# A DLRM tower on one core: a lighter first block, lookups in quarters, and the layers of the last block but one moved to the end

**Profiler page.** The page is one execution under the profiler, slowest core; times in us unless marked ns, Lnnn a source line. Parts: engine busy times, 40 slices in busy tenths (PEclk is TensorE's granted clock), DMA queues, the critical chain, the costliest instruction groups (busy, mean ns, idle before and its releaser), DMA issues.

```text
span 419.2 us, 14322 instructions
## 1 busy us (share of the span) xinstructions
PE 359.4 (86%) x6272; PEld 321.1 (77%) x6272; DVE 259.1 (62%) x789; ACT 121.6 (29%) x235; POOL 248.4 (59%) x263
## 2 busy tenths in 40 slices
PE   0871879969999999999999989999999999959137
PEld 0861768868889888998899879988898889849136
DVE  4781988768885488547864778557854885321021
ACT  2331422343223322242223322332234222323102
POOL 5777536777777677766775767766767676300000
PEclk9995899989999999999999999999999999978759
DMA  7999323325743473328532744367334752230320
GB/s 191 262 229 238 105 65 85 100 73 138 154 111 79 93 183 97 84 65 189 108 87 70 159 130 97 71 144 137 90 72 110 169 105 60 58 93 2 67 58 0
DMA packets 59535, 46.38 MB, mean 111 GB/s; under 512 B 38435, under 2 KB 53634, under 8 KB 59473
## 3 DMA queue, kind: packets, MB, share of 16 engines
q1 hardware_dynamic: 51281, 28.68, 29.9%
q0 software_dynamic: 8192, 16.79, 16.8%
HBM read 38.36 MB, written 7.09 MB: 108 GB/s over the span
## 4 chain that ended last, share of the span: by engine, by line
PE 73%; DVE 9%; DMA 9%; issue 3%; SPq 3%; ACT 1%; POOL 1%; DVEq 0%; POOLq 0%
PE onehot_ps L563 25%; PE onehot_ps L565 17%; PE dots_ps L591 10%; DVE mask L463 6%; PE tile_ps L575 5%; PE mlp_ps L597 5%; PE mlp_ps L598 5%; PE mlp_ps L599 5%; DMA idb<-ids_onehot 3%; DMA dots_dram<-dots 2%; DMA rows<-tbl,idx 2%; PE mlp_ps L633 2%; SPq L241 2%; DVE z_lo L502 1%; SPq L250 1%
## 5 line engine op out<-in xcount | busy, mean ns | idle before, releaser
L328 POOL DMA_INDIRECT rows<-tbl,idx x256 | 247.7, 967 | 111.9 <-issue 67.5
L463 DVE TENSOR_SCALAR mask<-idb,cmp 125x256 fp32r<-125x256 int32 x704 | 216.1, 378 | 83.2 <-PE onehot_ps L565 69.8
L563 PE MATMUL onehot_ps<-mask,tab_hi 125*128 125x256 f32 x704 | 198.4, 315 | 34.3 <-DVE mask L463 23.8
L565 PE MATMUL onehot_ps<-mask,tab_lo 125*128 125x256 f32 x704 | 182.5, 288 | 0.0
L563 PEld LDWEIGHTS onehot_ps<-mask,tab_hi 125*128 125x128 f32 x704 | 137.5, 195 | 51.8 <-issue 25.8
L565 PEld LDWEIGHTS onehot_ps<-mask,tab_lo 125*128 125x128 f32 x704 | 138.5, 197 | 0.0
L344 ACT COPY emb<-onehot_ps 128x512 f32<-128x512 f32 (+1 forms) x48 | 31.8, 662 | 124.7 <-PE onehot_ps L565 124.7
L591 PE MATMUL dots_ps<-emb 128*27 128x27 f32 x4096 | 54.0, 192 | 5.0 <-issue 3.4
L591 PEld LDWEIGHTS dots_ps<-emb 128*27 128x27 f32 x4096 | 44.6, 104 | 17.3 <-issue 15.0
L354 ACT COPY emb<-tile_ps 128x512 f32<-128x512 f32 x64 | 37.5, 585 | 45.2 <-PE tile_ps L575 45.2
L597 PE MATMUL mlp_ps<-z_hi,w_hi 125*128 125x256 f32 (+1 forms) x96 | 30.0, 313 | 16.4 <-DVE z_lo L502 16.3
(11 more groups left out here) (30 smaller groups left out, 156.1 us busy)
## 6 DMA issues: line engine op xcount, KB each, us to landing
idb<-ids_onehot SPq DMA_DIRECT2D x88, 128.0 KB
dots_dram<-dots SPq DMA_DIRECT2D x28, 216.0 KB
emb<-tbl SPq DMA_DIRECT2D x11, 448.0 KB
rows<-tbl,idx POOLq DMA_INDIRECT x256
zT<-dots_dram SPq DMA_DIRECT2D x14, 117.0 KB
dots_dram<-dots SPq DMA_DIRECT2D x8, 108.0 KB, 2.4
zT<-dots_dram SPq DMA_DIRECT2D x7, 104.0 KB
emb<-tbl SPq DMA_DIRECT2D x11, 52.0 KB
```

The source lines that it names most:

```text
L328: nc.gpsimd.indirect_dma_start(rows[:, n % RING, i, :], None, tables[GATHERED[r]][:, :], bass.IndirectOffsetOnAxis(idx[:, t * NG + r:t * N ...
L463: made = nc.vector.tensor_scalar(mask[0:VP, n % MASK_RING, c, :], idb[0:VP, k % IDB_RING, :], cmp[0:VP, at:at + 1], None, ALU.is_equal)
L563: nc.tensor.matmul(out, tab_hi[0:VP, f, at, :], mask[0:VP, k % MASK_RING, c, :], start=(at == 0), stop=False)
L565: done = nc.tensor.matmul(out, tab_lo[0:VP, f, at, :], mask[0:VP, k % MASK_RING, c, :], start=False, stop=(at == CHUNKS - 1))
```

**Timings so far.**

| | us |
|---|---|
| median of 3 runs | 423.28 (421.43 to 425.06) |
| profiled execution | 421.02 |
| its span | 419.2 |
| TensorE busy (matmuls) | 359.4, 86% |
| VectorE busy | 259.1, 62% |
| GpSimd busy | 248.4, 59% |
| ScalarE busy | 121.6, 29% |
| mean granted TensorE clock | 0.951 |

**Computes.**

```python
e = jnp.stack([tbl_0[ids[:, 0]], tbl_1[ids[:, 1]], ...], axis=1)      # 2048 x 27 x 128
dot = jnp.einsum('bnd,bmd->bnm', e, e)                                # lower triangle only
h = jnp.concatenate([z, dense_ctx], axis=1)                           # z: the 351 pairs
h = jnp.maximum(h @ W_top1 + b_top1, 0.0)
h = jnp.maximum(h @ W_top2 + b_top2, 0.0)
y = h @ W_top3
```

**Modification.** In block 0 only seven of the eleven features are looked up; the other four are gathered from their tables, as a fifth group of each of the first two tiles. Tables 7 to 10 are loaded after the first seven and the ids, the weights after all tables; the low halves of tables 8 to 10 are made between the masks of block 0's first units. Lookups are dealt out to the units in quarters, six each to units 0 to 3, five each to units 4 to 7. The splits of z stand one by one between the masks of unit 3, a fourth of layer 1 in each of units 3 to 6, layer 2 in unit 7, layer 3 in unit 0 of the block after. The layers of block 6 move behind the dots of block 7, ahead of block 7's own. At the end SP stores both halves of the dots before it loads them. In each block the ids of lookup 5 and the store of y go behind the load of z.

```diff
+NO_FIRST = 7
+LATE = ONEHOT[NO_FIRST:]
+GROUP = 4
+NGR = NG // GROUP
+NGR_FIRST = NGR + len(LATE) // GROUP
+def looked_up(b):
+    return NO if b > 0 else NO_FIRST
+def lookup(b, f):
+    return f if b == 0 else NO_FIRST + NO * (b - 1) + f
+def groups(t):
+    return NGR if t >= TILES else NGR_FIRST
+def group(t, g):
+    return NGR_FIRST * min(t, TILES) + NGR * max(t - TILES, 0) + g
+def group_slot(g):
+    return GROUP * g if g < NGR else NG + NO_FIRST
...
-LOOKED_UP = {0: [0, 1], 1: [2, 3], 2: [4], 3: [5, 6], 4: [7], 5: [8], 6: [9], 7: [10]}
-GROUP_AT = {0: 0, 1: 1, 2: 2, 3: 3}
-FIRST_GROUP_AT = {0: 0, 2: 1, 4: 2, 6: 3}
+PARTS_UNTIL = [6, 12, 18, 24, 29, 34, 39, NO * PARTS]
+SPLIT_Z_AT, LAYER1_AT, SPLIT_H1_AT, LAYER2_AT, LAYER3_AT = 3, (3, 4, 5, 6), (5, 7), 7, 0
+GROUPS_AT = {0: [0], 1: [1], 2: [2], 3: [3, 4]}
+FIRST_GROUPS_AT = {1: 0, 2: 1, 3: 2, 5: 3, 6: 4}
+def unit_parts(u):
+    return [(k // PARTS, k % PARTS) for k in range(PARTS_UNTIL[u - 1] if u > 0 else 0, PARTS_UNTIL[u])]
...
 # SP, beginning
-            for f in range(IDB_RING, STAGES):
+            for f in range(IDB_RING, NO_FIRST):
                 load_table(f)
-            load_idb(0, 4)
+                load_idb(0, f)
+            for f in range(NO_FIRST, NO):
+                load_table(f)
+                load_idb(1, f - NO_FIRST)
             load_weights()
-            load_table(7)
-            load_idb(0, 5)
...
 # SP, in block b
-                if b >= 2:
-                    store_y(b - 2)
                 if b < LAST:
                     load_idb(b + 1, 4)
-                    load_idb(b + 1, 5)
                 if b > 0:
                     load_dense(b - 1)
                     sp.wait_ge(dots_out[(b - 1) % 2], 16 * QUAD * ((b - 1) // 2 + 1))
                     load_z(b - 1, 0, slice(0, BLK), NQ, z_in)
+                if b < LAST:
+                    load_idb(b + 1, 5)
+                if b >= 2:
+                    store_y(b - 2)
...
 # SP, end
-            store_y(LAST - 1)
-            load_dense(LAST)
             for q in range(TILES):
                 sp.wait_ge(dots_ps_empty, UNITS * LAST + UNITS_TILE * (q + 1))
                 store_dots(LAST, q * P * half, dots[:, LAST % 2, q * half:(q + 1) * half], NQ // TILES,
-                           last_out)
-                sp.wait_ge(last_out, 16 * QUAD * (q + 1))
+                           last_out[q])
+            load_dense(LAST)
+            for q in range(TILES):
+                sp.wait_ge(last_out[q], 16 * QUAD)
                 load_z(LAST, q * P * half, slice(q * P, (q + 1) * P), NQ // TILES,
                        z_in if q == 0 else last_z_in)
+            store_y(LAST - 1)
+            sp.wait_ge(y_out, 16 * LAST)
             store_y(LAST)
...
 # GpSimd
-                for g, group in enumerate(GROUPS):
-                    n = NGR * t + g
+                for g in range(groups(t)):
+                    n = group(t, g)
...
 # ScalarE
-            act.wait_ge(lo_ready, NO)
+            for f in range(NO_FIRST + 2, NO):
+                split_hi(f)
...
+            for b in (LAST - 1, LAST):
+                for k in range(M1 // 2):
+                    relu1(b, k)
+                relu2(b)
+                empty_y(b)
...
 # VectorE
+            for f in range(NO_FIRST):
+                for h in range(PARTS):
+                    if f == 0 and h == PARTS - 1:
+                        split_lo(0)
+                    if h == PARTS - 1:
+                        split_lo(f + 1)
+                    masks(0, f, h)
...
                     if b < LAST:
+                        for i, (f, h) in enumerate(unit_parts(u)):
+                            masks(b + 1, f, h)
+                            if b == 0 and h == PARTS - 1 and NO_FIRST + 1 + f < NO:
+                                split_lo(NO_FIRST + 1 + f)
+                            if b > 0 and u == SPLIT_Z_AT and i % 2 == 1:
+                                split_z(b - 1, i // 2)
+                            if b > 0 and i == 1 and u in SPLIT_H1_AT:
+                                split_h1(b - 1, SPLIT_H1_AT.index(u))
...
 # TensorE
                     dot_unit(b, u)
                     if b < LAST:
-                        for f in LOOKED_UP[u]:
-                            onehot(b + 1, f)
+                        for f, h in unit_parts(u):
+                            onehot(b + 1, f, h)
+                    if b > 1 and u == LAYER3_AT:
+                        layer3(b - 2)
+                    if 0 < b < LAST:
+                        if u in LAYER1_AT:
+                            layer1(b - 1, LAYER1_AT.index(u))
+                        if u == LAYER2_AT:
                             layer2(b - 1)
...
+            for b in (LAST - 1, LAST):
+                for m in range(M1):
+                    layer1(b, m)
+                layer2(b)
+                layer3(b)
```

More of the change, by code:

```diff
@@ L50, with pairs, pair @@
 RING = 5
-def ring_uses(n):
-    return sum(len(GROUPS[k % NGR]) for k in range(n % RING, n + 1, RING))
+def looked_up(b):
+    return NO if b > 0 else NO_FIRST
+def pairs(b):
+    return (looked_up(b) + 1) // 2
+def lookup(b, f):
+    return f if b == 0 else NO_FIRST + NO * (b - 1) + f
+def pair(b, v):
+    return v if b == 0 else pairs(0) + pairs(1) * (b - 1) + v
+def groups(t):
[4 more added lines that the diff above has]
+    return GROUP * g if g < NGR else NG + NO_FIRST
 UNIT_Q = 8
@@ L113, in build @@
         emb = sb("emb", [P, 2, BLK * SLOT], f32)
-        rows = sb("rows", [P, RING, 4, D], f32)
-        idx = sb("idx", [P, NT * NG], i32)
+        rows = sb("rows", [P, RING, GROUP, D], f32)
+        idx = sb("idx", [P, group(NT, 0) * GROUP], i32)
         idb = sb("idb", [P, IDB_RING, BLK], i32)
@@ L174, in build @@
         dots_out = [sem(f"dots_out{k}") for k in range(2)]
-        last_out = sem("last_out")
+        last_out = [sem(f"last_out{q}") for q in range(TILES)]
         z_in = [sem(f"z_in{c}") for c in range(3)]
@@ L340, in empty_onehot @@
             def empty_onehot(b, v):
[L341 to L345, removed]
+                a, z = 2 * v, min(2 * v + 2, looked_up(b))
+                act.wait_ge(mask_used, PARTS * lookup(b, z))
+                nc.scalar.copy(samples[b % 2][:, :, NG + a:NG + z],
+                               onehot_ps[:, pair(b, v) % 2, 0:(z - a) * BLK].rearrange(
                                    "p (k b) -> p b k", k=z - a)
@@ L544, in _, with onehot @@
                         split_w2_lo()
[L545 to L549, removed]
+            for b in (LAST - 1, LAST):
+                for c in range(3):
+                    split_z(b, c)
+                for k in range(M1 // 2):
+                    split_h1(b, k)
         @block.tensor
         def _(pe):
-            def onehot(b, f):
-                n = NPO * b + f // 2
-                if f % 2 == 0 and n >= 2:
+            def onehot(b, f, h):
+                n = pair(b, f // 2)
+                if f % 2 == 0 and h == 0 and n >= 2:
@@ L556, in onehot @@
                     pe.wait_ge(onehot_ps_empty, n - 1)
+                if b == 0 and h == 0:
+                    pe.wait_ge(lo_ready, f + 1)
+                if b == 1 and h == 0 and f >= NO_FIRST:
+                    pe.wait_ge(lo_ready, f + 1)
                 out = onehot_ps[:, n % 2, f % 2 * BLK:(f % 2 + 1) * BLK]
-                for h in range(PARTS):
-                    k = PARTS * (NO * b + f) + h
-                    pe.wait_ge(mask_ready, k + 1)
-                    for c in range(PART):
-                        at = h * PART + c
-                        nc.tensor.matmul(out, tab_hi[0:VP, f, at, :], mask[0:VP, k % MASK_RING, c, :],
-                                         start=(at == 0), stop=False)
-                        done = nc.tensor.matmul(out, tab_lo[0:VP, f, at, :], mask[0:VP, k % MASK_RING, c, :],
-                                                start=False, stop=(at == CHUNKS - 1))
-                    done.then_inc(mask_used, 1)
+                k = PARTS * lookup(b, f) + h
@@ new lines, in onehot @@
+                pe.wait_ge(mask_ready, k + 1)
+                for c in range(PART):
+                    at = h * PART + c
+                    nc.tensor.matmul(out, tab_hi[0:VP, f, at, :], mask[0:VP, k % MASK_RING, c, :],
+                                     start=(at == 0), stop=False)
+                    done = nc.tensor.matmul(out, tab_lo[0:VP, f, at, :], mask[0:VP, k % MASK_RING, c, :],
+                                            start=False, stop=(at == CHUNKS - 1))
+                done.then_inc(mask_used, 1)
@@ L569, in tile_group @@
             def tile_group(t, g):
-                n = NGR * t + g
+                n = group(t, g)
                 if n >= 2:
                     pe.wait_ge(tile_ps_empty, n - 1)
-                pe.wait_ge(gathered[n % RING], 16 * ring_uses(n))
-                for i in range(len(GROUPS[g])):
+                pe.wait_ge(gathered[n % RING], 16 * GROUP * (n // RING + 1))
```

(4 more changed lines are left out.)

204 lines of the change are left out of this document (78 added, 126 removed).

**Forecast.** TensorE bounds the blocks, VectorE the start before and GpSimd's gathers after. 419.2 - 18 - 1 - 5.5 - 17 = 377.7 us of span, 379.5 by the profile, 381 as a median; range 367 to 392.

**After the run.** Run time went down by 8.8%.

The median fell from 423.69 to 386.68 us (385.45 to 391.25): a ratio of 0.912, 95% interval 0.907 to 0.917. The changed kernel run again beside later experiments gave 386.16 us, ratio 0.912 (0.908 to 0.916). The longest of the four runs, 391.25, is 1.5% above the shortest and does not enter the ratio. The profiled execution took 387.6 us, 1.8 more than its span of 385.8, and stands 0.9 above the median. The mean granted clock rose from 0.951 to 0.969.

The account below looks back on a forecast made before the run.

Parts of the forecast that it names:

- Start, -18: Up to block 1: GpSimd's gathers decide, so block 1 begins at 82.5 us against 100.7.
- near 38: Program start: without the hole and four lookups, first dots come near 38 us instead of 61.3.
- the late table loads and the weights: Block 0: four late table loads and the weights are covered by GpSimd's gather pace.
- Block 1, -1: Block 1: follows the gathers for three units, then its own pace; 43.2 us against 44.2.
- the low one: Last gather before block 1: lands 2.4 us behind its issue, not about 6.7, as no table is in flight.
- rival 3: Start is late: gathers land 6.7 us behind issue, late tables hold ScalarE, block 1 at 90; 389 us, chance 0.11.
- Blocks 2 to 6, 43.2: Spread quarters: 3.9 us above TensorE's own 39.3 gives 43.2 a block instead of 44.3; -5.5 for five.
- Rival 2: Blocks: TensorE reaches its pace, six quarters and z splits cost it nothing; 40.5 a block, 365 us, chance 0.12.
- End, -17: From block 7's start to the end: 35.8 us instead of 52.7, block 6's layers filling TensorE's 13.0 us wait.
- two long stalls called "issue": Dots of block 7: TensorE's stalls called "issue" take 3.4 us in two, within 12.5 us of dots.
- That SP's order matters: End: the second half's store follows the last dots at once, where SP came to it only at 396.75 before.
- The rule weighed: Port sharing of VectorE and GpSimd: eleven table halves stay eleven, priced at nothing, 2 us at most.

Follow-up runs that it names:

- experiment 1: Changed kernel with its start undone: eleven lookups in block 0, weights amid the tables; 400.91 us, ratio 0.947 to the kernel before.
- experiment 2: Changed kernel with eleven lookups in block 0 and no extra gathers, weights still last; 392.94 us, ratio 0.928 to the kernel before.
- experiment 5: Changed kernel with its end undone: block 6's layers in units 2 and 3 of block 7, SP's order as before; 398.39 us, ratio 0.942.
- experiment 4: Changed kernel with the spreading undone: lookups, splits and layers in the units of before; 388.04 us, ratio 0.916 to the kernel before.
- experiment 3: Changed kernel with only the weights undone: seven lookups, weights amid the tables; 386.79 us, ratio 0.914 to the kernel before.
- experiment 8: Changed kernel with only 64 of 256 ids compared per mask after the first three quarters, matmuls unchanged; 378.15 us, ratio 0.894.
- experiment 9: Changed kernel with masks made and released by single chunks, a ring of 7 instead of 3 pairs; 373.83 us, ratio 0.884.
- experiment 6: Changed kernel with only SP's order at the end undone: first half stored and loaded before the second's store; 387.99 us, ratio 0.913.
- experiment 7: Changed kernel with layer 1 of block 6 between block 7's dots, behind units 5, 6 and 7; 387.44 us, ratio 0.918.

**Why the prediction was right, and where its terms were off.**

The time (381 forecast, 386.7 measured) was right, and so was the sign of every term but block 1's. The mechanism held at the start and at the end, as experiments 1, 2 and 5 show by undoing them; that the spreading won anything is not shown by a time (experiment 4). The span came out 8.1 us over its sum (385.8 for 377.7), and the median only 5.7, by luck: I added 3.3 from span to median, as a profiled execution below its median had it (the figures given would make 4.1, and 381.8), and this time the profiled execution stood above, so that 0.9 was enough. The 8.1 come from these terms.

- *Start, -18: right.* First dots 40.61 for "near 38" (with a wait of 2.69 us for a gather just before them), the 60th gather at 78.79 for 79.2, block 1 at 82.67 for 82.5. Part of the reasoning was idle: I took 10.24 us of hole away and let GpSimd's pace cover only "the late table loads and the weights". Experiment 3 shows that by block 2 it covers a hole of 7.35 us as well.
- *Block 1, -1: wrong by 4 us, the largest miss.* "I take the low one, as no table is in flight": of the ends 2.4 and 6.7 behind a gather's issue, the low one was near for the 60th (82.67 is 2.9 behind it), but the 72nd landed 5.6 behind (6.50 from its start), with z and ids in flight instead of tables: the price of rival 3, at another place. TensorE stood for 0.92 us before unit 1 and 2.74 before unit 3. Behind the second wait the clock stood at its lower level, which I had not priced: unit 3 took 1.3 us longer than in block 2. The changed kernel's second run shows the same wait (2.52 us, at 100.88), with a granted clock of 0.72 from 100 to 106.
- *Blocks 2 to 6, 43.2: 43.57 measured, 1.7 over in all, by luck: two errors cancel.* TensorE's own pace is near 41.0 and not 39.3 (experiments 8 and 9); the masks cost about 2.5 and not 3.9. Rival 2 treated the masks as a matter of VectorE's work; experiment 9 removes their cost with the same work, by a finer ring. Its 40.5 us a block were nearly reached, but not by this change.
- *End, -17: -14.7 measured.* The dots of block 7 took 14.47 for 12.5, as its two long stalls called "issue", 2.46 and 2.60 us, are more than the 3.4 I put for them. Behind the last dots 23.55 for 23.3. That SP's order matters was an idle step (experiment 6).
- *The rule weighed*: pricing it at nothing held. GpSimd's 264 gathers took 251.0 us, 0.951 each, against 0.94 undisturbed: 3 us in all at most, where a half cost up to 1.08 before. The row of 2.02 us that I set beside the rule is not the usual case: of the eleven halves before, three stood beside a gather of 1.56, 1.75 or 2.02 us, six beside gathers of at most 0.97 and two beside none.

Each part undone alone costs, by its ratio, 14.5 (start), 1.7 (spreading, not told apart from nothing) and 12.4 us (end): 28.6 of 37. With the start or the spreading undone the traces show block 1 shorter, by 4.4 and 2.7 us, as the late gather goes with them; the rest stays unapportioned.

**What to carry over.**

When two engines share a short ring and the producer has time to spare, look at the step of the handing over and the depth before the work of either: here half the step and one chunk more in the ring were worth 12 us, as much as moving layers into an idle end. When a start is shortened, ask which engine was quietly ahead; here GpSimd's gathers became the pace, and 15 us of VectorE's work taken away beside them were worth 7, and a hole of 7 us nothing. Price a transfer's landing with what will be in flight then, not with a quiet row. Add up the misses of the terms, too, and not only the miss of the total: here luck had hidden 2.4 us.

**Not expected of the hardware.**

- A gather's way from its start to its use went from 3.9 us (78.79 to 82.67) to 6.50 with the DMA engines at 0.93, while GpSimd kept starting one every 1.25 us: its own rows don't show the lateness. In the first 40.61 us, with the DMA engines at 0.92, the 24th gather took 6.4 from its start at 33.17 to its use at 39.59.
- After the wait of 2.74 us for rows, with TensorE busy for 3.71 of 6 us, the granted clock was 0.50 over the next 6 us, though TensorE was busy for 5.49 of them; I had expected the lower level only at the program's ends. Where no such wait came (experiment 3), the clock did not fall there.
- In block 7, where dots follow dots, TensorE's sequencer stalls for 2.46 and 2.60 us ("issue"); with layer 1 between the dots (experiment 7) the longest stall was 1.9. Why it stalls no run here shows.
